# Four-layer graph network on 8 cores: order of the work ahead of attention layer 1, rows and transposes by pairs, and two more GAT steps per layer whose mask comes from TensorE

**Profiler page.** The page is one execution under the profiler, slowest core; times in us unless marked ns, Lnnn a source line. Parts: engine busy times, 40 slices in busy tenths (PEclk is TensorE's granted clock), DMA queues, the critical chain, the costliest instruction groups (busy, mean ns, idle before and its releaser), DMA issues. The chain is left out here.

```text
span 217.0 us, 4945 instructions; the slowest of 8 cores (215.6 to 217.0 us)
## 1 busy us (share of the span) xinstructions
PE 186.9 (86%) x1709; PEld 126.2 (58%) x1731; DVE 172.2 (79%) x511; ACT 104.8 (48%) x161; POOL 127.2 (59%) x119
## 2 busy tenths in 40 slices
PE   6768889989999989888989989799998879787693
PEld 6435557658543436444546666556587766576683
DVE  2769994486699679778887887898998988999842
ACT  2175557433326544544555757221365734555461
POOL 3443465270643977878786599045488962038690
PEclk9999999999999999999999999999999999999999
DMA  4999200000111122100000000000000000000001
GB/s 120 250 328 309 40 0 3 3 2 0 33 44 42 44 52 53 37 0 3 3 2 3 0 3 3 0 0 3 2 0 0 3 0 0 6 0 0 24 27 48
DMA packets 8632, 8.08 MB, mean 37 GB/s; under 512 B 2208, under 2 KB 7584, under 8 KB 8608
## 3 DMA queue, kind: packets, MB, share of 16 engines
q1 hardware_dynamic: 8608, 7.76, 12.8%
HBM read 5.65 MB, written 0.52 MB: 28 GB/s over the span
## 5 line engine op out<-in xcount | busy, mean ns | idle before, releaser
L1431 POOL TENSOR_TENSOR p_lo<-p 128x1024 f16<-128x1024 f32 (+1 forms) x36 | 59.6, 1664 | 30.3 <-ACT p L938 30.1
L938 ACT ACTIVATE p<-bank 128x1024 f32<-128x1024 f32 (+1 forms) x48 | 42.2, 882 | 35.1 <-PE bank L663 22.4
L1469 POOL TENSOR_TENSOR p<-p,mask_t 128x512 f32<-128x512 f32 x28 | 32.3, 1180 | 15.7 <-DVE p L1310 15.3
L816 PE MATMUL bank<-v,adj_sb 128*128 128x129 f32 x256 | 35.5, 285 | 5.4 <-ACT adj_sb L968 4.7
L816 PEld LDWEIGHTS bank<-v,adj_sb 128*128 128x128 f32 x256 | 30.9, 191 | 9.8 <-issue 5.5
L1191 DVE CUSTOM_DVE_ANT_0 junk<-bank,mask_a 128x512 bf16<-128x512 f32 x40 | 26.4, 688 | 9.5 <-PE bank L619 8.8
L968 ACT ACTIVATE adj_sb<-p,s_col 128x512 f32<-128x512 f32 x32 | 23.1, 721 | 21.3 <-POOL p L1469 16.3
L1191 DVE CUSTOM_DVE_ANT_0 junk<-bank,mask_a,mx_half 128x512 bf16<-128x512 f32 x40 | 28.6, 748 | 3.4 <-PE bank L619 2.0
L1310 DVE SCALAR_TENSOR_TENSOR p<-adj_sb,s_fall,bank 128x512 f32<-128x512 f32 x28 | 19.8, 742 | 1.1 <-PE bank L799 1.1
L708 PEld LDWEIGHTS bank<-v,p 128*128 128x128 bf16 x256 | 16.4, 97 | 7.1 <-issue 4.8
L708 PE MATMUL bank<-v,p 128*128 128x66 f16 x256 | 18.4, 191 | 2.3 <-DVE p_lo L1197 0.7
(11 more groups left out here) (156 smaller groups left out, 366.7 us busy)
## 6 DMA issues: line engine op xcount, KB each, us to landing
adj_sb<-in_adj SPq DMA_DIRECT2D x8, 512.0 KB, 10.9
x_sb<-in_x SPq DMA_DIRECT2D x2, 256.0 KB, 4.0
st_k<-high SPq DMA_DIRECT2D x16, 32.0 KB, 1.8
st_q<-high SPq DMA_DIRECT2D x16, 32.0 KB, 1.9
out<-x_sb SPq DMA_DIRECT2D x4, 128.0 KB, 1.8
w_v<-in_v SPq DMA_DIRECT2D x4, 64.0 KB, 6.8
st_k<-low SPq DMA_DIRECT2D x8, 32.0 KB, 1.9
st_q<-low SPq DMA_DIRECT2D x8, 32.0 KB, 1.9
```

What stands on the lines that cost most here:

```text
L816: last = pe.matmul(bank[:, bk, col:col + VW], p_gat[:, gat_step(layer, s) % P_PLACES, tile_cols(n)], values[:, kt], start=first, stop=(kt ...
L938: act.activation(p32[:, at, 0:width], flat, ACT.Exp, scale=scale).then_inc(exp_done, 1)
L1431: pool.tensor_tensor(p_lo[:, at, cols], p32[:, at, cols], p_hi[:, at, cols], ALU.subtract)\
L1469: pool.tensor_tensor(at, at, mask_t[:, kt, cols_of(hf)], ALU.add).then_inc(zm_pool, 1)
```

**Timings so far.**

| what | before |
|---|---|
| median of 3 runs | 220.06 us (219.21 to 220.63) |
| the profiled execution's time, and its span | 218.77 us, 217.0 us |
| spans of the 8 cores | 215.6 to 217.0 us |
| granted TensorE clock, mean of each core | 0.998 to 1.000 |
| busy TensorE, VectorE | 186.9 us (86%), 172.2 us (79%) |
| busy GpSimd, ScalarE | 127.2 us (59%), 104.8 us (48%) |
| VectorE in 88 to 130 us (the layer 1 loop) | 34.25 of 42 us |
| VectorE in 140 to 150, 184 to 192, 192 to 200 us | 9.12 of 10, 7.59 of 8, 8.00 of 8 us |
| GpSimd and VectorE in 160 to 175 us | 13.16 and 14.25 of 15 us |

**Reference program.**

```python
x: (8, 1024, 128) f32; adj: (1024, 1024) int32, the same for all graphs
h = relu(layernorm(x)); x = x + L0(h)   # single-head attention, masked by adj, q/k 64 wide
h = relu(layernorm(x)); x = x + L1(h)   # 4 heads of 32, masked, then @ Wo.T + bo
h = relu(layernorm(x)); x = x + L2(h)   # GAT
h = relu(layernorm(x)); x = x + L3(h)   # GAT
# L0: softmax(where(adj > 0, (h Ws)(h Wt)^T, -9e15)) @ (h Wc)
# L2: h = layernorm((h * node_weights + node_bias + h) @ W) * gamma + beta
#     e = leaky_relu(s1[:, None] + s2[None, :], 0.2); s1 = h @ a1; s2 = h @ a2
#     elu(softmax(where(adj > 0, e, -9e15)) @ h + h)
# L3: h = h @ W; the same e; softmax(where(adj > 0, e, -9e15)) @ h
```

**Patch.** Before the maxima of layer 1, the first two are moved ahead of the second half's rows, and the low parts of the first queries and keys behind them; the fold of weights gets bank 7 for itself; the copies that stack the operands of layer 1 are issued in another order, the high parts as soon as they exist. In the second halves of layers 1, 2 and 3 the transposes go by pairs of tiles (TP), in layer 1 the key product follows by pairs, in layer 2 the value product (VP). The statistics of (2, 1) and (3, 1) go by pairs, and their centred rows are made on ScalarE. Steps 8 and 9 of both GAT layers become fused steps. The last exponent of layer 2 goes ahead of the ELU additions, exponent 10 ahead of the division. Filling products are added in the opening of layer 0 and their numbers changed in later ones.

```diff
-ACT_ROWS = ((2, 0),)
+ACT_ROWS = ((2, 0), (2, 1), (3, 1))
+BY_PAIRS = ((1, 1), (2, 1), (3, 1))
+STATS_BY_PAIRS = ((2, 1), (3, 1))
 DVE_MASK = ()
 POOL_TILES = (2,)
-FUSED = (0, 1)
+FUSED = (0, 1, 8, 9)
...
-    put(*s1(0, 0, 1, 0), ("TURN", 1), ("MASK", 2), ("MASK", 3), *s1(0, 0, 3, 0), ("TURN", 3), ("SET1",))
-    put(*s1(0, 0, 0, 1), *s1(0, 0, 1, 1), *s1(0, 0, 2, 0), ("TURN", 2), *s1(0, 0, 3, 1), ("V", 0, 0), *s1(0, 0, 2, 1))
+    put(*s1(0, 0, 1, 0), ("TURN", 1), ("MASK", 2), ("MASK", 3), *s1(0, 0, 3, 0), ("WARM", 4, 7), ("TURN", 3), ("SET1",))
+    put(*s1(0, 0, 0, 1), *s1(0, 0, 1, 1), ("WARM", 2, 7), *s1(0, 0, 2, 0), ("TURN", 2), *s1(0, 0, 3, 1), ("V", 0, 0), *s1(0, 0, 2, 1))
...
-    put(("QK", 1, 1, 0), ("QK", 1, 0, 0), ("LN", 1, 1), ("QL", 1, 1, 0), ("QL", 1, 0, 0), ("V", 1, 0), ("FOLD",), ("WARM", 5, 4))
-    put(("NR", 1, 1), ("T", 1, 1), ("FOLD2",), ("BIAS", 0), *s1(1, 0, 0, 0), ("WARM", 2, 4), ("QK", 1, 1, 1), *s1(1, 0, 1, 0))
-    put(*s1(1, 0, 2, 0), *s1(1, 0, 3, 0), ("V", 1, 1), *s1(1, 0, 0, 1), *s1(1, 0, 1, 1), ("WARM", 3, 3), *s1(1, 0, 2, 1))
-    put(*s1(1, 0, 3, 1), ("WARM", 5, 3), ("M", 1, 0), ("QL", 1, 1, 1), ("VL", 1, 0), ("VL", 1, 1))
+    put(("QK", 1, 1, 0), ("QK", 1, 0, 0), ("LN", 1, 1), ("V", 1, 0), *s1(1, 0, 0, 0), *s1(1, 0, 1, 0), ("FOLD",), ("WARM", 5, 3), ("FOLD2",))
+    put(("NR", 1, 1), ("TP", 1, 1, 0), ("TP", 1, 1, 1), ("BIAS", 0), ("QL", 1, 1, 0), ("QL", 1, 0, 0))
+    put(("QK", 1, 1, 1), *s1(1, 0, 2, 0), *s1(1, 0, 3, 0), ("V", 1, 1), *s1(1, 0, 0, 1), *s1(1, 0, 1, 1), ("WARM", 3, 3), *s1(1, 0, 2, 1))
+    put(*s1(1, 0, 3, 1), ("WARM", 4, 3), ("M", 1, 0), ("QL", 1, 1, 1), ("VL", 1, 0), ("VL", 1, 1))
...
         if layer == 2:
-            put(("LN", 2, 1), ("WARM", 12), ("NR", 2, 1), ("T", 2, 1), ("WARM", 3), *g[0][0][2:], g[1][0][0], ("V", 2, 1))
+            put(("LN", 2, 1), ("WARM", 12), ("NR", 2, 1), ("TP", 2, 1, 0), ("TP", 2, 1, 1), ("WARM", 2), *g[0][0][2:], g[1][0][0],
+                ("VP", 1, 0), ("VP", 1, 1))
             put(("SC", 2, 1), ("SA", 2, 0), ("V2", 0), ("LN2", 1), *g[1][0][1:3], ("WARM", 13), ("SV", 2, 1), ("SB", 2, 1))
             put(("WARM", 13), ("N2", 1), *g[0][1], ("V2", 1), ("C", 2, 0), g[1][0][3], ("CM", 2, 0), ("CB", 2, 0))
         else:
             put(("T", 3, 0), ("WARM", 9), ("ELU", 1), ("LN", 3, 1), ("NR", 3, 1), ("SC", 3, 0), ("V", 3, 0), ("SV", 3, 0))
-            put(("T", 3, 1), ("SB", 3, 0), ("VC", 3, 0), *g[0][0][0:3], ("WARM", 2), ("SC", 3, 1), ("SV", 3, 1), ("WARM", 1))
-            put(("SB", 3, 1), ("SA", 3, 0), g[0][0][3], ("V", 3, 1), *g[0][1], ("WARM", 2), ("C", 3, 0), g[1][0][0])
+            put(("TP", 3, 1, 0), ("TP", 3, 1, 1), ("SB", 3, 0), ("VC", 3, 0), *g[0][0][0:3], ("WARM", 6), ("SC", 3, 1), ("SV", 3, 1), ("WARM", 2))
+            put(("SB", 3, 1), ("SA", 3, 0), g[0][0][3], ("V", 3, 1), *g[0][1], ("WARM", 5), ("C", 3, 0), g[1][0][0])
             put(("CM", 3, 0), ("CB", 3, 0), ("VC", 3, 1))
         steps = 2 * T
...
-        ahead[10] = [("DIV", layer, 0, 0), *exponent(10), ("DIV", layer, 0, 1), *exponent(11), *exponent(12)]
+        ahead[10] = [*exponent(10), ("DIV", layer, 0, 0), *exponent(11), ("DIV", layer, 0, 1), *exponent(12)]
         ahead[11] = [("POS", 0)] * (layer == 2) + exponent(13)
         ahead[12] = exponent(14)
-        ahead[13] = [("ELU", 0)] * (layer == 2) + exponent(15)
+        ahead[13] = exponent(15) + [("ELU", 0)] * (layer == 2)
...
             if s == 0:
                 put(("CM", layer, 1), ("SA", layer, 1))
-            if s == T:
-                put(("CB", layer, 1))
+            if s == (T if layer == 2 else T + 1):
...
-HELD_BANK = {("QK", 0, 1, 0): 3, ("QK", 0, 1, 1): 4, ("T", 1, 0): 5, ("T", 1, 1): 3, ("QK", 1, 1, 1): 4, ("V", 1, 0): 6,
+HELD_BANK = {("FOLD",): 7, ("FOLD2",): 7, ("QK", 1, 1, 0): 4, ("QK", 0, 1, 0): 3, ("QK", 0, 1, 1): 4, ("T", 1, 0): 5, ("TP", 1, 1, 0): 3, ("TP", 1, 1, 1): 7, ("QK", 1, 1, 1): 4, ("V", 1, 0): 6,
              ("V", 1, 1): 5, ("V", 0, 0): 5, ("QK", 0, 0, 1): 6,
              ("SB", 2, 0): 4, ("SB", 2, 1): 7, ("SB", 3, 0): 4, ("SB", 3, 1): 7}
...
+            def stack_high(i, hf, h):
+
+                sp.wait_ge(hi_ready, nth("QK", 1, i, hf))
+                rows, dst = slice(h * DH, (h + 1) * DH), (st_q, st_k)[i][h]
+                for n in (0, 1) if i == 0 else (0, 2):
+                    sp.dma_start(dst[n * DH:(n + 1) * DH, cols_of(hf)], high1[i][rows, cols_of(hf)])\
+                        .then_inc(st_in[i][h][hf], 16)
+
+            def stack_low(i, hf, h):
+
+                sp.wait_ge(qk_ready, nth("QL", 1, i, hf))
+                rows, dst = slice(h * DH, (h + 1) * DH), (st_q, st_k)[i][h]
+                n = 2 if i == 0 else 1
+                sp.dma_start(dst[n * DH:(n + 1) * DH, cols_of(hf)], low1[i][rows, cols_of(hf)])\
+                    .then_inc(st_in[i][h][hf], 16)
+
             def stack(i, hf, h):
-
-                sp.wait_ge(qk_ready, nth("QL", 1, i, hf))
-                high, low, dst = high1[i], low1[i], (st_q, st_k)[i]
-                rows = slice(h * DH, (h + 1) * DH)
-                for n, src in enumerate((high, high, low) if i == 0 else (high, low, high)):
-                    sp.dma_start(dst[h][n * DH:(n + 1) * DH, cols_of(hf)], src[rows, cols_of(hf)])\
-                        .then_inc(st_in[i][h][hf], 16)
+                stack_high(i, hf, h)
+                stack_low(i, hf, h)
...
-            for h in range(2):
-                stack(1, 0, h)
-                stack(0, 0, h)
-            for h in range(2):
-                stack(1, 1, h)
+            stack_high(1, 0, 0)
+            stack_high(0, 0, 0)
+            stack_low(1, 0, 0)
+            stack_low(0, 0, 0)
+            stack_high(1, 1, 0)
+            stack(1, 0, 1)
+            stack_low(1, 1, 0)
+            stack(0, 0, 1)
+            stack(1, 1, 1)
...
+            def transpose_pair(layer, hf, pair):
+                bk = take("TP", layer, hf, pair)
+                if (layer, pair) == (1, 1):
+                    pe.wait_ge(folded, 2)
+                for n in range(2):
+                    t = hf * HT + 2 * pair + n
+                    pe.wait_ge(ln_ready, HT * (nth("NR", layer, hf) - 1) + 2 * pair + n + 1)
+                    last = pe.transpose(bk[:, tile_cols(n)], hn[:, t], ident_f[:])
+                last.then_inc(wk_full, 1)
+
+            def project_pair(hf, pair):
+                bk = take("VP", hf, pair)
+                pe.wait_ge(h_ready, turned(2, hf, pair))
+                for n in range(2):
+                    last = pe.matmul(bk[:, tile_cols(n)], h_t[:, tile_cols(hf * HT + 2 * pair + n)], w_sb["v2"][:],
+                                     start=(n == 0), stop=(n == 1), skip_group_check=True)
+                last.then_inc(wk_full, 1)
+
             def project_qk(layer, i, hf):
                 bk = take("QK", layer, i, hf)
                 if layer == 0:
                     pe.wait_ge(w0_in[("q0", "k0")[i]], 16)
                 else:
                     pe.wait_ge(w_in[1], 16 * 5)
...
+                if (i, hf) == (1, 1) and layer == 1:
+                    pe.wait_ge(qk_ready, nth("QL", 1, 1, 0))
+                    for pair in range(2):
+                        pe.wait_ge(h_ready, turned(1, 1, pair))
+                        at = slice(pair * 2 * P, (pair + 1) * 2 * P)
+                        last = pe.matmul(bk[:, at], weight[:], h_t[:, HALF + at.start:HALF + at.stop], start=(pair == 0),
+                                         stop=(pair == 1), skip_group_check=True)
+                    last.then_inc(wk_full, 1)
+                    return
...
             def negative_rows(layer, hf):
 
-                act.wait_ge(var_ready, nth("LN", layer, hf))
                 for n in range(HT):
                     t = hf * HT + n
+                    if n % 2 == 0:
+                        act.wait_ge(var_ready, counted(layer, hf, n // 2 if (layer, hf) in STATS_BY_PAIRS else 1))
                     act.activation(hn[:, t], x_sb[:, t], ACT.Identity, bias=mean_var[:, hf, n, 0:1], scale=-1.0)\
                         .then_inc(ln_ready, 1)
...
             def norm_stats(layer, hf):
                 wait_rows(dve, layer, hf)
-                for n in range(HT):
-                    last = dve.bn_stats(stats[:, hf, n], x_sb[:, hf * HT + n])
-                last.then_inc(stat_s, 1)
-                dve.wait_ge(stat_s, nth("LN", layer, hf))
-                for n in range(HT):
-                    last = dve.bn_aggr(mean_var[:, hf, n], stats[:, hf, n])
-                last.then_inc(var_ready, 1)
+                pairs = 2 if (layer, hf) in STATS_BY_PAIRS else 1
+                for pair in range(pairs):
+                    tiles = range(pair * 2, pair * 2 + 2) if pairs == 2 else range(HT)
+                    for n in tiles:
+                        last = dve.bn_stats(stats[:, hf, n], x_sb[:, hf * HT + n])
+                    last.then_inc(stat_s, 1)
```

(63 more changed lines are left out.)

**After the run.** New time over old: 0.9882, so faster.

| | before | after |
|---|---|---|
| median (11 runs each) | 220.07 us (218.3 to 220.84) | 217.31 us (217.09 to 218.46) |
| ratio, 95% interval | | 0.9882 (0.9862 to 0.9903) |
| the profiled execution's time, and its span | 218.77, 217.0 us | 217.12, 215.3 us |
| busy TensorE, VectorE | 186.9, 172.2 us | 192.3, 170.3 us |
| busy GpSimd, ScalarE | 127.2, 104.8 us | 122.6, 108.0 us |

A forecast was written before the change was run, and what follows sets the result against it. VectorE and GpSimd were taken to set the pace where the change acts. Gains of 1.5, 1.8, 0.7 and 0.4 us sum to 4.4, less 0.7 gives 3.7: from 220.06 to 216.4 us, between 213.6 and 219.2.

The forecast's parts named there:

- No gain was counted for the fillers: Before the second attention layer and at both ends of the GAT layers: granted clock 1.00, so filling products count for nothing.
- 1.5 us of VectorE's idle time ahead of layer 1: Ahead of layer 1: two maxima before the row normalisation and the last key product by pairs save 1.5 of 1.92 us.
- less 0.7 lost in the loop: Layer 1's loop: an allowance of 0.7 us, taken off the sum, for what it may lose of the earlier start.
- The rival that the later low parts would delay layer 1's first scores: Layer 1: stacked operands land 2.5 us later; if first scores wait and the ends give nothing, 222.6 us; slower overall 0.05.
- 0.88 us of subtractions off VectorE in each opening, 1.8 us for both: Openings of layers 2 and 3: four subtractions move to ScalarE; VectorE nearly full, so 0.88 us each time, 1.8 us.
- 0.7 us at layer 2's end: Layer 2's end: last exponent before the ELU additions, two GpSimd maskings fewer, VectorE's own work unchanged: 0.7 us gained.
- 0.4 us at layer 3's end: Last layer: two GpSimd maskings fewer, worth 2.3 us, but TensorE becomes the limit and gets two mask products: 0.4 us.

**Why the time fell by 2.8 us, where 3.7 were forecast.**

The main cause has two parts. The new order of the GAT steps, with two more steps of each layer masked on TensorE, made every core earlier: alone on the kernel before it measured a ratio of 0.9916, 1.8 us, and 1.91 us in the median core. The six filling products of the opening, forecast as worth nothing, kept single cores from losing TensorE's clock: without them the kernel after took 218.62 us instead of 217.31. They are worth that only on top of the rest; alone on the kernel before they measured 0.9974 (0.9940 to 1.0009), not clear of noise. The reordering ahead of layer 1 and in the two openings gave the median core nothing: it gained 1.58 us with them and 1.91 us without. The forecast of faster was right and its size 0.9 us off. That it came so near is luck: two of its terms for every core were not there at all, one was half of what came, and a term set at nothing made up for part of that.

- **No gain was counted for the fillers, since the clock was granted in full: failed, 1.3 us.** The forecast read this from one profiled execution, where every core had 0.998 or more. It was a kind one: 25 other executions of that kernel each had at least one core below 0.995, and such cores had a mean span of 217.92 us beside 216.01 us for the others. The time is the slowest core's. With the whole change it is 2 cores of 88, and the timed median gains more than the median core. How much of this the added fillers of layer 3's opening do was not measured.
- **1.5 us of VectorE's idle time ahead of layer 1, less 0.7 lost in the loop: failed in both.** VectorE waited 1.92 us in front of its maxima, and 1.73 us of waiting are left, because the third maximum still waits for keys that are made from the second half's rows. The first exponential of layer 1 came 0.63 us earlier in the median core, of which 0.16 was there before layer 1, and 16 us later the lead was 0.06. TensorE waits near 80 us for stacked operands, whose copies are issued one each 0.6 us; that wait, 0.4 us in the median core before, became 1.0 us. The queue of the copies had stood still from 63.3 to 65.0 us for a low part not yet made. With two copies in the other order the wait was gone and the lead stayed (0.60 to 0.64 us). The rival that the later low parts would delay layer 1's first scores did not come true; their lateness showed here, at the fourth head.
- **0.88 us of subtractions off VectorE in each opening, 1.8 us for both: failed, 0.2 us was lost.** In layer 2 the values were ready earlier, and just so a VectorE addition of 8 columns fell beside a GpSimd instruction and took 0.90 us instead of 0.17, on all 8 cores; with GpSimd's work placed later the opening gave 0.88 us, the forecast amount. In layer 3 the opening became 0.35 us longer: the split transpose shifted the turn of the work banks, and the second half's score product waited until ScalarE had read the first half's values, at 183.76 us. With the pair put into another bank, and the fillers split anew, the first shift came 0.6 us earlier. VectorE being nearly full did not make its work the only thing on the path.
- **0.7 us at layer 2's end, out of VectorE's waiting, since its own work stays: failed in that premise.** The end gave 1.33 us, but VectorE's waiting fell by only 0.12 us (0.34 less ahead of the division, 0.22 more ahead of the half's first exponents). Its work did not stay: the ELU additions took 1.82 us instead of 2.47 and the positive part 0.68 instead of 1.21, 1.18 us together. The same times stand in the run with the GAT steps alone. Both are additions beside GpSimd's maskings; whether the fewer maskings or the new places between them shortened them was not tried apart.
- **0.4 us at layer 3's end, since TensorE becomes the limit: right in size, the reason only in part.** It measured 0.43 us, and 0.44 with the GAT steps alone, although 2.3 us of masking left GpSimd. TensorE was no limit by itself: it stood idle for 0.88 us there, and GpSimd needs the same 1.13 us for a step.

The forecast's terms for every core, 3.7 us, stand against 1.58 us measured in the median core. The other 1.2 us of the 2.76 agree with the 1.3 us that taking the six fillers out cost.

**What to carry to other kernels.**

Where the time is that of the slowest of several cores, read the granted clock of every core in many executions, and not from the one that was profiled: a wait of TensorE for a late input may cost nothing there and 1.9 us in the next execution. When one item in a ring of buffers is split in two, write down again who follows whom in each buffer; the new wait can be on a reader that has nothing to do with the data. An earlier start is only kept if the next serial queue, here the copies, is also fed earlier. And an engine's work is not a constant: when another engine's work moves, look again at how long its instructions take.

**What was not expected of the hardware.**

A loss of TensorE's clock shows where it does its work, not where its cause lies: with the six fillers taken out, TensorE was busy on one core for 1.38 us of 14 to 18 us at a granted clock of 1.00, and the 0.60 stands in 18 to 22 us, where it was busy for 3.46 us. Nor does the same wait always bring the loss: another core of that execution was busy for 1.30 us of the same 4 us and kept 1.00. And an instruction of 128x8 elements can cost as much as one of 128x512: 0.90 us for the addition of 8 columns, against 0.74 us for a whole exponent of 512, because it waited for a GpSimd instruction inside its own duration, where no row shows a wait.
